# The second attention stage without its hardware loop: one convolution block as diagonal products on TensorE, the exponential left in PSUM, the RMS factor applied in the last addition

### What is the reference?

```python
def mamba2_block(u, ...):                       # d_inner 256, 4 heads of 64, state 128
    zxbcdt = u @ in_proj_w.T
    z, xBC, dt = zxbcdt[..., :256], zxbcdt[..., 256:768], softplus(zxbcdt[..., -4:] + dt_bias)
    conv = depthwise_causal_conv(xBC, conv_w)    # 512 channels, 4 taps
    xBC = silu(conv + conv_b)
    xh, Bm, Cm = xBC[..., :256], xBC[..., 256:384], xBC[..., 384:]
    y = ssd(xh * dt, -exp(A_log) * dt, Bm, Cm)   # chunked scan
    y = (y + xh * D_skip) * silu(z)
    y = y * rsqrt(mean(y * y) + 1e-5) * norm_w
    return y @ ssm_out_w.T
y_fwd, y_rev = mamba2_block(x), flip(mamba2_block(flip(x)))
h = h + (concat([y_fwd, y_rev]) @ fuse_w.T + fuse_b)   # x = layernorm(h)
```

### What was edited?

The hardware loop is replaced by eight steps written out, with constant waits. Convolution block 0 becomes four products per direction on TensorE with a diagonal matrix of one tap each (`front_conv`), accumulated in PSUM, and its SiLU reads PSUM; `products` and `conv_sums` are gone. Block 1 is computed on VectorE in the same way as blocks 2 and 3. The layer norm's scaling moves from VectorE to ScalarE. The exponential is written back into its PSUM bank, and the mask product reads it there; TensorE may refill this bank only after that product. The normalisation of `y` by its RMS is no longer a pass of its own: the two directions are projected into separate banks, and the last addition to `h` multiplies by the factor. The bias is added to `h` by GpSimd beforehand. All 16 late gathers are issued in one go.

```diff
+            for t in range(MT):
+                nc.vector.tensor_scalar(k["mdiag"][:, t, :], k["ident"][:], k["mtap"][:, 0, t:t + 1], None, ALU.mult)
...
         yt = [sb(f"yt{i}", [P, 4, P]) for i in range(2)]
...
-        YT, OUT_BANK, SUM_BANK, FRONT_BANK = bank[0:2], bank[2], bank[6], (bank[4], bank[6], bank[5], bank[7])
+        YT, OUT_BANK, SUM_BANK, FRONT_BANK = bank[0:2], bank[2:4], bank[6], (bank[4], bank[6], bank[5], bank[7])
...
-            def scale(s, u):
...
+            def shift(s):
                 dve.wait_ge(rstd_ready, s + 1)
-                for j in range(NT):
-                    tile = h[:, bass.ds(NT * s + j, 1), :].rearrange("p a d -> p (a d)")
-                    last = nc.vector.tensor_scalar(f["xn"][u][:, j, :], tile, f["mv"][:, j, 0:1],
-                                                   f["rstd"][:, j:j + 1], ALU.subtract, ALU.mult)
-                last.then_inc(xn_ready, 1)
+                if s >= 1:
+                    dve.wait_ge(xn_ready, NT * s)
+                nc.vector.scalar_tensor_tensor(nmr[:], f["mv"][:, :, 0], -1.0, f["rstd"][:], ALU.mult,
+                                               ALU.mult).then_inc(nmr_ready, 1)
...
-            def block1(s, u, first=False):
...
-                nc.vector.tensor_tensor(mixer[:, c], decay[c % 2][:],
+                nc.vector.tensor_tensor(mixer[:, c], SEG[c % 2][:].rearrange("p (h l) -> p h l", h=NH),
...
+            def finish(s):
+                dve.wait_ge(out_ready, 2 * NT * (s + 1))
+                dve.wait_ge(rr_ready, 2 * s + 2)
+                dve.wait_ge(biased, s + 1)
+                for d in range(2):
+                    for j in range(NT):
+                        c = chunk_of(d, j)
+                        ins = nc.vector.scalar_tensor_tensor(h[:, NT * s + j, :], OUT_BANK[d][:, D * j:D * (j + 1)],
+                                                             rr[:, c:c + 1], h[:, NT * s + j, :], ALU.mult, ALU.add)
+                        if d == 0:
+                            n = st.mark(ins)
+                    if d == 0:
+                        st.need(n)
+                ins.then_inc(out_used, 1)
+            dve.wait_ge(edges, 2)
...
             for s in range(2):
                 stats(s)
-                scale(s, s)
-                block1(s, s, first=s == 0)
+                shift(s)
                 dt_in(s)
+                conv(s, s, 1)
+                dt_out(s, s)
                 conv(s, s, 2)
-                dt_out(s, s)
                 conv(s, s, 3)
                 if s == 0:
                     for c in range(C):
-                        own(0, 0, c, first=True)
+                        own(0, 0, c)
                     mix(0, C - 1)
...
-            def norm(s, half):
-                dve.wait_ge(rr_ready, 2 * s + half + 1)
-                for c in range(NT * half, NT * (half + 1)):
-                    nc.vector.tensor_scalar(yn[:, c, :], y[:, c, :], rr[:, c:c + 1], None, ALU.mult).then_inc(yn_ready, 1)
-            def step(s, u, left):
-                if left:
-                    st.slab(s)
+            for s in range(NSEQ):
+                u, more, most = s % 2, s + 1 < NSEQ, s + 2 < NSEQ
                 for c in range(LEAD):
                     recur(s, u, c)
                 for c in range(C):
                     if c + LEAD < C:
                         recur(s, u, c + LEAD)
-                    if left:
+                    if more:
                         own(s + 1, 1 - u, c)
-                    if left == 2 and c == 2:
+                    if most and c == 2:
                         stats(s + 2)
-                    if left == 2 and c == 5:
-                        scale(s + 2, u)
-                    if c == 6:
-                        norm(s, 0)
-                if left:
+                    if most and c == 4:
+                        shift(s + 2)
+                if more:
                     mix(s + 1, C - 1)
-                norm(s, 1)
-                if left == 2:
-                    block1(s + 2, u)
+                if most:
                     dt_in(s + 2)
+                    conv(s + 2, u, 1)
+                    dt_out(s + 2, u)
                     conv(s + 2, u, 2)
-                    dt_out(s + 2, u)
-                dve.wait_ge(out_ready, NT * s + NT + 2)
-                n = st.mark(nc.vector.tensor_tensor(o[:], OUT_BANK[:].rearrange("p (j d) -> p j d", d=D),
-                                                    k["fuse_b"][:].unsqueeze(1).broadcast_to([P, NT, D]), ALU.add))
-                st.need(n)
-                hs = h[:, bass.ds(NT * s, NT), :]
-                nc.vector.tensor_tensor(hs, hs, o[:], ALU.add).then_inc(out_used, 1)
-                if left == 2:
+                finish(s)
+                if most:
                     conv(s + 2, u, 3)
-                if left == 2:
-                    st.end()
-            slabs(dve, step)
         @block.gpsimd
...
-            def conv_sums(s, u, blk):
...
+            def bias(s):
+                pool.wait_ge(xn_ready, NT * (s + 1))
+                nc.gpsimd.tensor_tensor(h[:, NT * s:NT * (s + 1), :], h[:, NT * s:NT * (s + 1), :],
+                                        k["fuse_b"][:].unsqueeze(1).broadcast_to([P, NT, D]),
+                                        ALU.add).then_inc(biased, 1)
             for s in range(2):
                 rstd_steps(nc, pool, f, k, var_ready, var_eps, rstd_ready, s + 1)
                 if s == 0:
-                    late_gather(nc, pool, k, range(FIRST_LATE), back, rows_out, late_gathered)
-                for blk in range(HB):
-                    conv_sums(s, s, blk)
-                if s == 0:
-                    late_gather(nc, pool, k, range(FIRST_LATE, LATE), back, rows_out, late_gathered)
-                if s == 0:
+                    late_gather(nc, pool, k, range(LATE), back, rows_out, late_gathered)
...
-                if left == 2:
-                    for blk in range(HB):
-                        conv_sums(s + 2, u, blk)
-            slabs(pool, step)
+                if s >= NSEQ - NSEQ // GROUPS:
+                    pool.wait_ge(late_added, LATE)
+                bias(s)
...
+            def front_conv(s, d):
+                pe.wait_ge(front_used, FRONT * s + 5 + d)
+                for t in range(MT):
+                    last = nc.tensor.matmul(FRONT_BANK[d][:], k["mdiag"][:, t, :], xbc[:, 0, span(t, d)],
+                                            start=(t == 0), stop=(t == MT - 1))
+                last.then_inc(conv0_ready, 1)
             def dt_sums(s, u):
...
-                    pe.wait_ge(decay_ready, C * s + c - 1)
+                    pe.wait_ge(mixer_ready, C * s + c - 1)
...
                 def output(j):
-                    pe.wait_ge(yt_used, NT * s + j + 2)
-                    for n in range(4):
-                        last = nc.tensor.matmul(OUT_BANK[:, D * j:D * (j + 1)], yt[j % 2][:, n, :],
-                                                k["fuse_w"][:, n % HB, n // HB, :], start=(n == 0), stop=(n == 3))
-                    last.then_inc(out_ready, 1)
-                pe.wait_ge(yn_ready, C * s + C)
+                    pe.wait_ge(yt_used, NT * s + j + 1)
+                    for d in range(2):
+                        for g in range(HB):
+                            last = nc.tensor.matmul(OUT_BANK[d][:, D * j:D * (j + 1)], yt[j % 2][:, HB * d + g, :],
+                                                    k["fuse_w"][:, g, d, :], start=(g == 0), stop=(g == HB - 1))
+                        last.then_inc(out_ready, 1)
+                pe.wait_ge(y2_ready, C * (s + 1))
+                pe.wait_ge(st_used, CS * (s + 1))
                 for j in range(NT):
                     if j >= 2:
-                        pe.wait_ge(yt_used, NT * s + j)
+                        pe.wait_ge(yt_used, NT * s + j - 1)
                     for n in range(4):
                         d, g = n // HB, n % HB
-                        c = 2 * j if d == 0 else 2 * (NT - 1 - j) + 1
-                        last = nc.tensor.transpose(YT[j % 2][:, P * n:P * (n + 1)], yn[:, c, P * g:P * (g + 1)],
-                                                   k["ident"][:])
+                        last = nc.tensor.transpose(YT[j % 2][:, P * n:P * (n + 1)],
+                                                   y[:, chunk_of(d, j), P * g:P * (g + 1)], k["ident"][:])
                     last.then_inc(yt_ready, 1)
-                    if left == 2 and 1 <= j <= 2:
-                        front_z(s + 2, u, j - 1)
+                    if most and j == 0:
+                        front_z(s + 2, u, 0)
+                        front_conv(s + 2, 0)
+                    if most and j == 1:
+                        front_z(s + 2, u, 1)
+                        front_conv(s + 2, 1)
                     if j >= 1:
                         output(j - 1)
                 output(NT - 1)
-                if left == 2:
+                if most:
```

(174 more changed lines are left out.)

56 lines of the change are left out of this document (17 added, 39 removed).

### What did one profiled run look like?

How to read it: one execution, slowest core, us unless ns; L and a number is a source line. 1 busy time by engine, 2 the same in 40 slices (tenths; PEclk the granted TensorE clock), 3 DMA queues, 4 the chain that set the end, 5 groups by cost and what they waited for, 6 DMA issues and landing times. The chain is left out here.

```text
span 1143.3 us, 16479 instructions
## 1 busy us (share of the span) xinstructions
PE 819.0 (72%) x4419; PEld 634.8 (56%) x4419; DVE 774.1 (68%) x1856; ACT 455.6 (40%) x1138; POOL 550.7 (48%) x589
## 2 busy tenths in 40 slices
PE   2599999837599546497877878687878754199920
PEld 2255455427599523275757566666666754198810
DVE  0548888566455576789898988888887566055643
ACT  2544343102366443435454445445453210077710
POOL 6442222213705185436464645555555125773775
PEclk9799999975699867679797979797978965599965
DMA  5058000000223240000000000000000000254632
GB/s 101 12 154 217 1 0 1 1 0 19 89 75 96 70 97 7 0 1 1 1 1 0 0 0 0 0 0 0 0 1 1 1 1 33 67 152 131 160 108 76
DMA packets 85282, 47.87 MB, mean 42 GB/s; under 512 B 23028, under 2 KB 80632, under 8 KB 85240
## 3 DMA queue, kind: packets, MB, share of 16 engines
q1 hardware_dynamic: 60216, 24.55, 8.5%
q0 software_dynamic: 7168, 14.69, 4.6%
q10 hardware_dynamic: 17856, 8.13, 2.4%
HBM read 25.72 MB, written 21.63 MB: 41 GB/s over the span
## 5 line engine op out<-in xcount | busy, mean ns | idle before, releaser
L1673 DVE COPY s_we<-experts 128x642 f32 (+1 forms) x124 | 76.4, 617 | 64.3 <-DVE s_ys L1681 61.3
L1843 ACT ACTIVATE s_hid<-s_bank,s_we 128x128 f32<-128x128 f32 x340 | 101.2, 366 | 43.8 <-PE s_bank L1816 40.9
L1816 PE MATMUL s_bank<-s_xt,s_we 128*128 128x128 f32 x680 | 102.3, 285 | 1.5 <-issue 0.5
L1805 PE MATMUL s_bank<-s_we,s_hid 128*128 128x128 f32 x680 | 98.9, 279 | 0.6 <-ACT s_hid L1843 0.6
L673 PE MATMUL a_bank<-a_xf,a_back_w 128*128 128x512 f32 x224 | 97.5, 592 | 0.0
L1816 PEld LDWEIGHTS s_bank<-s_xt,s_we 128*128 128x128 f32 x680 | 88.8, 197 | 5.4 <-issue 3.9
L1805 PEld LDWEIGHTS s_bank<-s_we,s_hid 128*128 128x128 f32 x680 | 86.6, 193 | 2.2 <-ACT s_hid L1843 0.9
L522 DVE SCALAR_TENSOR_TENSOR a_conved<-a_xp,tap,a_conved 128x512 f32<-128x512 f32 x96 | 78.4, 819 | 12.8 <-ACT a_conved L734 9.9
L1713 POOL DMA_INDIRECT rows_in<-s_xn_all,s_pos x64 | 63.0, 984 | 37.3 <-issue 19.2
L1722 POOL DMA_INDIRECT s_back<-rows_out,s_pos x64 | 62.6, 978 | 36.9 <-issue 18.9
L1267 PE MATMUL c_bank<-c_xdt,c_mixer 128*128 128x64 f32 x512 | 72.7, 291 | 0.0
(11 more groups left out here) (247 smaller groups left out, 2111.0 us busy)
## 6 DMA issues: line engine op xcount, KB each, us to landing
s_xs<-rows_in SPq DMA_DIRECT2D x124, 64.0 KB, 2.0
rows_out<-s_ys ACTq DMA_DIRECT2D x124, 64.0 KB, 1.9
rows_in<-zeros SPq DMA_DIRECT2D x1, 4992.0 KB, 20.0
experts<-in_L_ffn_W SPq DMA_DIRECT2D x1, 2048.0 KB, 9.7
experts<-in_L_ffn_W SPq DMA_DIRECT2D x4, 512.0 KB, 6.4
out<-h SPq DMA_DIRECT2D x8, 256.0 KB, 2.4
experts<-in_L_ffn_b SPq DMA_DIRECT2D x8, 128.0 KB, 4.6
experts<-in_L_ffn_w SPq DMA_DIRECT2D x1, 1024.0 KB, 6.1
```

The costliest lines, as they stand in the source:

```text
L1673: nc.vector.tensor_copy(we[u][:], k[f"experts{n}"][:, bass.ds(e, 1), :].rearrange("p a c -> p (a c)")).then_inc(w_copied, 1)
L1805: last = nc.tensor.matmul(bank[4 + v % 2][:, 0:D], hid[v][:, g, :], we[v][:, W2.start + D * g:W2.start + D * (g + 1)], start=(g == 0), sto ...
L1816: last = nc.tensor.matmul(bank[2 + v % 2][:, P * g:P * (g + 1)], we[v][:, W1.start + P * g:W1.start + P * (g + 1)], xt[v][:], start=True, ...
L1843: last = nc.scalar.activation(hid[v][:, g, :], bank[2 + v % 2][:, P * g:P * (g + 1)], func, bias=we[v][:, B1.start + g:B1.start + g + 1])
```

### How long did it take before?

| | before |
|---|---|
| time, median of 3 | 1146.84 us |
| profiled execution, its own time | 1145.19 us |
| its span | 1143.3 us |
| mean granted TensorE clock | 0.822 |
| TensorE matmul busy | 819.0 us (72%) |
| TensorE weight load busy | 634.8 us (56%) |
| VectorE busy | 774.1 us (68%) |
| ScalarE busy | 455.6 us (40%) |
| GpSimd busy | 550.7 us (48%) |

### What happened to the run time?

The kernel now needs 5.8% less time.

The kernel after takes 1079.55 us (median of 4 runs, 1078.02 to 1080.9) against 1146.55 us in the same session: ratio 0.9417, 95% interval 0.9399 to 0.9435, so 67 us less. 1112 us (1090 to 1130) had been forecast.

What follows compares the result with a forecast made beforehand. TensorE was taken to bound the chunk loop and, after the change, the front, VectorE the serial fronts; savings of 18, 13 and 4 us sum to 35 us, giving 1112 us, 8 times in 10 between 1090 and 1130 us.

Steps and rivals of the forecast that it cites:

- The bound of the front: Front of each step: VectorE full before the change, TensorE becoming the bound after it, with 7.5 us of added products.
- VectorE's own part: VectorE's work in the front between input products and residual: about 14 us instead of 19.
- Six steps at 3 us each: Six steps with a front: products end 2.5 us earlier, then about 15.5 us, then additions 2.4 instead of 1.9; 18 us saved.
- The serial fronts at 6 to 7 us each: Two serial fronts ahead of the first step, bound by VectorE: 6 to 7 us off each, 13 us.
- The last two steps at 4 us: Last two steps of mixer 1: no longer wait for the RMS pass, 4 us saved.
- The mask product out of PSUM: Chunk loop: the mask product from PSUM gains little, as TensorE's work there stays as it was.
- The slower ending: Diagonal products, transposes, outputs at 1.2 GHz: eight fronts about 9 us longer against a gain of 5, near 1175 us; slower 0.05.

### Why the prediction fell short

**The main cause of the gain.** GpSimd's additions of the convolution had kept VectorE waiting in every front (the stretch of norm, input products, convolution and SiLU that prepares a slab), and the change takes them away. With nine idle additions of 128x512 per front put back into the new kernel, on tiles that nobody reads, it took 1128.3 us instead of 1079.6: by the ratios to the old kernel 48 of the 67 us came back. With the old kernel's sums cut to 16 of 512 columns and nothing else of the change, it took 1070.8 instead of 1146.5 us. With its loop written out and nothing else changed, it took 1145.5 instead of 1147.8 us.

**The bound of the front, right.** The prediction had VectorE bound the front before the change and TensorE after it. The trace agrees: before, VectorE was busy 10.74 of 11 us at the end of a step; after, TensorE was busy 14.00 of 14 us in the front, with VectorE idle for 5.03 us ahead of the residual addition. VectorE's own part, put at 14 us, was too large: from the first product with a tap to the last tap ahead of the addition it took 10.0 us. As VectorE no longer bounds the front, this changed nothing.

**Six steps at 3 us each, too small.** A step goes from one residual addition to the next. The steps got 5.1 us shorter (58.9 to 53.8, mean of five). The part up to the end of the input products shrank by 2.4 us, where 2.5 had been put without a reason; no run separates what did it, and the clock at the start of a step rose too (below). The part behind was sized at 15.5 us (diagonal products, transposes, outputs) and took 14.01, against 16.74 before: the products cost 0.90 us each (3.60 for four), transposes and outputs followed without a gap, and the 0.5 us for the longer residual addition had been charged though it lies in the first part. Together 2.1 us a step, 10 us over the five steps between the first and the sixth residual.

**The serial fronts at 6 to 7 us each, the largest miss.** The stretch from mixer 1's start to the first residual addition was put at 16 us less (13 for the two fronts, 3 for the first step) and got 28.1 us less. The hold of GpSimd was priced from one front of a looped step, where a tap took 1.67 us instead of 0.68. In the first front it was another size: one tap stood for 9.67 us while GpSimd ran seven additions in a row. From the first statistics to the first chunk-local transpose that front took 38.7 us before and 27.7 after; the chunk-local products 20.0 and 17.3; the second front, up to the first output of the recurrence, 39.8 and 31.7; the first step 54.4 and 48.1. With the nine idle additions put back the whole stretch was 152.1 us, against 152.9 before the change and 124.8 after.

**The last two steps at 4 us, too small.** They got 10.8 us shorter. No input products fill the time there, and TensorE's transposes stood waiting 3.20 and 4.83 us for the RMS pass. With the pass alone put back into the new kernel these two steps took 9.3 us more. Over the whole kernel it then took 1085.0 us, only 4 us more, as the five steps with a front came out 5.6 us shorter, not longer. A part of that is the last addition, 0.342 us with a per-row factor and 0.282 us with a constant; the rest isn't shown.

**The mask product out of PSUM, right.** Little had been expected of it, as TensorE bounds the chunk loop. With the exponential written to SBUF again in the new kernel, the time was the same within the intervals (1081.4 us), though the product's median rose from 0.68 to 1.12 us.

**The slower ending did not come.** It needed the diagonal products at 1.2 GHz, a clock read from 11 us that hold the end of a front and the start of the next step. Over the 13 us ahead of the residual addition (594 to 607 us) the old kernel had 0.73. The granted clock was 1.00 in the five fronts between the first and the sixth residual addition, with TensorE busy throughout. What a low clock costs is seen at a step's start: where TensorE was granted 0.66 in the first 10 us VectorE read the third chunk's state product 11.1 us after the residual addition began, where it was granted 1.00 after 9.25 us. Before the change TensorE had 0.50 in the first 6 us of every such step, after a front in which it was busy 5.36 of 13 us. With block 0 of the convolution put back on ScalarE and GpSimd, TensorE was busy 7.54 of 13 us in a front, and was granted 0.89 there and 0.66 in the first 10 us of the step behind it.

**What makes VectorE wait.** In these traces a VectorE operation with two tensor operands in SBUF (a tap, 0.74 us alone and 1.63 to 1.77 us beside additions; the mask product out of SBUF) takes longer while GpSimd computes, and so does the product that starts a block's sum, which has one (0.48 or 1.55 us). The mask product with an operand in PSUM doesn't (0.673 to 0.693 us). The Trainium skill, page "SBUF — State Buffer", section "Who interferes with whom", has this: VectorE and GpSimd share a pair of ports, held exclusively for a whole instruction. The trace agrees, with 1.12 against 0.68 us for the mask product. Read so, the loser waits for one instruction; in the first front the measurement differs, as VectorE waited for seven additions in a row in the old kernel (a tap of 9.67 us) and for nine in the new kernel with the idle additions (11.77 us). Why turns are taken in other fronts and not in this one stays open. That the additions follow directly on a run of indirect gathers isn't enough: they did so too with block 0 of the convolution put back, and there the first front's taps took 1.77 us at most. The gathers themselves held nothing up: the new kernel's first taps ran at 0.68 us beside them.

**The sum.** Of the 64.4 us between the start of mixer 1 and the last residual addition, 48.7 come back with the idle additions alone. The other 15.7 us are 11.5 in the last two steps, which the RMS pass explains in the main (9.3 us when put back alone), 3.4 in the five steps ahead of them and 0.8 ahead of those; no run assigns these last two.

### What carries over to other kernels?

Price GpSimd's work by what it does to VectorE, not by GpSimd's idle time: look for VectorE operations whose duration differs from that of the same shape elsewhere, above all their maximum, since a median of 1.76 us hid one of 9.67. Before a pass is moved off an engine, ask which stretches have nothing else to fill the wait: the RMS pass cost 9.3 us in two steps and nothing that the runs show in the other six. And price serial stretches from their own rows, not from a row of the steady state.

### What did the runs show that was not expected?

- One VectorE operation can be held for a whole run of GpSimd additions: 9.67 us over seven, and two taps 12.44 us over nine that took 11.04 us. In other fronts, and in a first front with six additions, the two engines took turns.
- Shortening GpSimd's operands to 16 of 512 columns is worth more (76 us) than the whole change (67 us), but it leaves out a part of the convolution. In the new kernel nine additions on idle tiles cost 48 us; six additions and seven ScalarE products in place of the diagonal products cost 21 us, with TensorE's clock lower as well.
- In a front with the diagonal products TensorE was busy for 14.00 of 14 us at a granted clock of 1.00; without them it was busy for 7.54 of 13 us at 0.89 in the new kernel, and for 5.36 of 13 us at 0.73 in the old one.
- A fused multiply-add of 128x128 with a per-row factor took 0.342 us, with a constant 0.282 us.
